# Moving the table chunks of the experts' stage, with the wide select in halves, and two subtractions of the opening

## The chip, the cores and the metric

The kernel runs on the 8 cores of one Trainium2 chip. Each core has a tensor engine (PE, with its weight loads PEld), a vector engine (DVE), a scalar engine (ACT), GpSimd (POOL) and a queue that issues DMAs (SP). Every engine works off its own list of instructions in order, and the engines wait for each other by semaphores. The metric is the device time of one execution in microseconds, that of the slowest core. The median of three runs of the kernel before is 370.92 us (370.51 to 370.98).

## The reference

Two transformer layers on a batch of 4 sequences of 512 tokens with 256 channels. Each layer computes `x + s * silu(f)`, where `s` is causal attention over 16 heads of the normed input and `f` a feed-forward part of the same input. In the first layer `f` is a mixture of seven routed experts (the best two of each token, by softmax) and a shared one. In the second layer the weights of `f` are looked up in a table of 16 numbers.

```python
# first layer, of every expert e
u = jnp.einsum('nh,ehi->eni', xt, Wup) + bup[:, None, :]
g = jax.nn.silu(jnp.einsum('eni,eij->enj', u, Wgate) + bgate[:, None, :]) * u
eo = jnp.einsum('enj,ejh->enh', g, Wdown) + bdown[:, None, :]
out = jnp.einsum('ne,enh->nh', probs, eo)
# second layer
def _ghost_linear(x, idx, lut):
    w = lut[idx]
    return jnp.einsum('bsh,oh->bso', x, w)
```

## The kernel before, in words

Two cores share a sequence. The stages follow each other on each core: an opening (norm, latents, routing logits), the heads of the first layer (to 157 us of the profile), the experts (to 250 us), the heads of the second layer, and a finish that multiplies by the looked-up weights. Every product is made exact in three passes: each operand has a high half, rounded by ACT, and a low half, the rest, by DVE or POOL (`matmul3`, lines 84 to 86).

**The table chunks.** The looked-up weights are 15 chunks of 288 columns, made beside the other stages: chunks 6, 7 and 8 in the experts' stage (`LUT_EXPERTS`). A chunk takes six steps. DVE makes the bits from the index (`lut_prepare`, lines 313 to 318, five instructions). POOL makes 8 leaves of the lowest bit (`lut_leaves`, line 327, eight instructions). DVE selects between leaves by the other bits with predicated copies (`lut_select`, line 350): the first level over four pairs, 1152 columns, then the later levels with 576 and 288 columns. ACT rounds the result (`lut_high`, line 355) and issues the DMA of the index two chunks on. POOL subtracts (`lut_low`, line 363). All chunks share one buffer of leaves and one of bits, so a chunk's leaves wait until the low half of the chunk before is done. A select waits for all eight leaves.

**The experts.** The list of each engine is written out by hand in places e = 0 to 8. On PE: the up product of expert e, the gate product of e-1, the down product of e-2. The gate product of an expert waits for the low half of the gated values of the expert before it (`glu_low`, line 1475) and for the low half of its up product (`up_low`, line 1447). On DVE a place is `up_low(e)`, `glu(e-1)` (line 1470), `scale(e)` (lines 1460 and 1462), `glu_low(e-1)`, and then the table steps. On POOL a place is the low half of the up weights of expert e+2, table steps, the low half of the gate weights of e+1 and that of the down weights of e, all by `low` (line 1301). ACT makes the high halves of the same weights (line 1391), rounds and applies silu. SP loads the next weights when POOL is done with those in the buffer. `chunk_of` says at which place a chunk starts: here chunk 6 at place 0, 7 at 2 and 8 at 4. Its bits come in that place, the leaves and the wide first level in the next, the later levels in the one after, and its high and low halves three places on.

After the last place come `closing.vector_weights` on DVE, the silu of the down products on ACT, and on DVE for each half of the channels a product (line 1497) and a sum (line 1499) that give the input of the second layer; PE's means wait for both sums.

**The opening.** DVE normalises the two halves of the tokens (line 471), then makes the latent key and value (line 644), then the two low halves of the normed input (line 475, after ACT's high halves, line 494), and goes on to the rotations of the first pair of heads (line 1074). PE's first keys wait for both low halves.

Of the kernel before, what the change touches and what calls it, by code (L numbers as in the profile page):

```python
# [72 lines left out]
HALVES = 2  # L73
# [266 lines left out]
def lut_select(nc, dve, g, lut, chunk, steps=FIRST_LEVEL + LATER_LEVELS):  # L340

    leaf, bits = g["leaf"], g["bits"]
    dve.wait_ge(lut.leaves_done, LUT_HALF * (chunk + 1))
    dve.wait_ge(lut.bits_done, LUT_PREPARED * (chunk + 1))
    for level, part in steps:
        pairs, gap, width = LUT_HALF >> level, 1 << (level - 1), part.stop - part.start
        at = leaf[:].rearrange("p (n two) c -> p n two c", n=pairs)
        mask = bits[:, level, :].unsqueeze(1).to_broadcast([P, width, LUT_CHUNK])
        wait(dve, lut.level_done, LUT_LEVELS * chunk + (level if level > 1 else 0))
        nc.vector.copy_predicated(at[:, part, 0, :], mask, at[:, part, gap, :]).then_inc(lut.level_done, width // 2 if level == 1 else 1)  # L350


def lut_high(nc, act, a, g, lut, chunk):
    act.wait_ge(lut.level_done, LUT_LEVELS * (chunk + 1))
    nc.scalar.activation(g["LH"][:, lut_columns(chunk)], g["leaf"][:, 0, :], ACT.Copy).then_inc(lut.hi, 1)  # L355
    if chunk + 2 < LUT_CHUNKS:
        load_index(act, a, g, lut, chunk + 2)


def lut_low(nc, pool, g, lut, chunk):  # L360
    cols = lut_columns(chunk)
    pool.wait_ge(lut.hi, chunk + 1)
    nc.gpsimd.tensor_tensor(g["LL"][:, cols], g["leaf"][:, 0, :], plain(g["LH"][:, cols]), ALU.subtract).then_inc(lut.lo, 1)  # L363
# [143 lines left out]
def start(nc, a, g, lut, staged, moe, st, k, scratch, banks, folds):  # L507
# [6 lines left out]
    norm = Norm(k, g, banks[1:3], banks[3:5], scratch)  # L514
# [104 lines left out]
    def vector(dve):  # L619
        def centred_low(h):  # L620
            dve.wait_ge(s.centred_hi, h + 1)
            nc.vector.tensor_tensor(CL[:, :, half(h)], g["GATE"][:, :, half(h)], plain(CH[:, :, half(h)]),
                                    ALU.subtract).then_inc(s.centred_lo, 1)
        nc.vector.memset(norm.eps[:], LN_EPS).then_inc(norm.sem.has_eps, 1)
        dve.wait_ge(s.const_made, 2)
        nc.vector.tensor_copy(g["ident_b"][:], g["ident"][:])
        norm.vector_centre(nc, dve, 0)
        centred_low(0)
        dve.wait_ge(s.w_hi, 1)
        nc.vector.tensor_tensor(WL[:], w[:], plain(WH[:]), ALU.subtract).then_inc(s.w_lo, 1)  # L630
        norm.vector_centre(nc, dve, 1)
        centred_low(1)
        dve.wait_ge(norm.sem.rstd_ready, HALVES)
        dve.wait_ge(s.q_ready, HALVES)
        nc.vector.scalar_tensor_tensor(out=QF[:], in0=q_ps[:], scalar=HD0 ** -0.5, in1=norm.rstd[:],
                                       op0=ALU.mult, op1=ALU.mult).then_inc(s.q_scaled, 1)
        dve.wait_ge(s.centred_lo, 2)
        norm.vector_normalise(nc, dve, 0)
        dve.wait_ge(s.q_hi, 1)
        nc.vector.tensor_tensor(st.QL[:, 0, :], QF[:], plain(st.QH[:, 0, :]), ALU.subtract).then_inc(s.q_lo, 1)  # L640
        folds.vector(nc, dve, 0, 0)
        norm.vector_normalise(nc, dve, 1)
        dve.wait_ge(s.k_ready, HALVES)
        nc.vector.tensor_tensor(KV[:], k_ps[:], norm.rstd[:], ALU.mult).then_inc(s.kv_ready, 1)
        for h in range(HALVES):
            norm.vector_low(nc, dve, h)
        dve.wait_ge(s.tables_loaded, 32)

    def vector_lookup(dve):
# [572 lines left out]
def experts(nc, a, g, lut, moe, st, ahead, later, own, above):  # L1222
# [1 line left out]

    X, XH, XL, GATE, ident = (g[i] for i in ("X", "XH", "XL", "GATE", "ident"))

    chunk_of = {2 * i: c for i, c in enumerate(LUT_EXPERTS)}
    SPREAD = 4
    with Stage(nc, "moe", last=True) as k:
        raw, loaded = moe.raw, moe.loaded  # L1230
# [65 lines left out]
        @block.gpsimd  # L1296
        def _(pool):
            def low(n, e):
                pool.wait_ge(w_hi[n], e + 1)
                wait(pool, used[n], uses(n) * (e - 1))  # L1300
                nc.gpsimd.tensor_tensor(lo[n][:, e % 2], raw[n][:, e % 2], plain(hi[n][:, e % 2]),  # L1301
                                        ALU.subtract).then_inc(w_lo[n], 1)
            for e in range(2):
                low("up", e)
                low("gate", e)
            for e in range(EXPERTS):
                if e + 2 < EXPERTS:
                    low("up", e + 2)
                if e - 3 in chunk_of:
                    lut_low(nc, pool, g, lut, chunk_of[e - 3])  # L1310
                if e - 1 in chunk_of:
                    lut_leaves(nc, pool, g, lut, chunk_of[e - 1])
                if e >= 1 and e + 1 < EXPERTS:
                    low("gate", e + 1)
                low("down", e)
            closing.gpsimd(pool)
            attention.gpsimd(pool)

# [67 lines left out]
        @block.scalar  # L1386
        def _(act):
            def high(n, e):
                act.wait_ge(loaded[n, e % 2], 16 * (e // 2 + 1))
                wait(act, used[n], uses(n) * (e - 1))  # L1390
                nc.scalar.activation(hi[n][:, e % 2], raw[n][:, e % 2], ACT.Copy).then_inc(w_hi[n], 1)  # L1391

            def up_high(e):
                act.wait_ge(s.up_ready, e + 1)
                wait(act, s.gate_ready, DC * (e - 1))
                for m in range(DC):
                    ins = nc.scalar.activation(UH[:, e % 2, m, :], ups[e % 2][:, m, :], ACT.Identity, bias=b_up[:, e, m:m + 1])
                ins.then_inc(s.up_hi, 1)

            def silu(e):  # L1400
                for m in range(DC):
                    act.wait_ge(s.gate_ready, DC * e + m + 1)
                    nc.scalar.activation(gate_ps[:, m, :], gate_ps[:, m, :], ACT.Silu, bias=b_gate[:, e, m:m + 1]).then_inc(s.silu_done, 1)  # L1403

            def glu_high(e):
                wait(act, s.down_ready, e - 1)
                for m in range(DC):
                    act.wait_ge(s.glu_done, DC * e + m + 1)
                    nc.scalar.activation(GH[:, e % 2, m, :], gate_ps[:, m, :], ACT.Copy).then_inc(s.glu_hi, 1)
            nc.scalar.preload_act_table_set(SILU)  # L1410
            for e in range(2):
                high("up", e)
                high("gate", e)
            act.wait_ge(s.attended, DC)
            nc.scalar.activation(att, attended_ps[:], ACT.Copy).then_inc(s.att_copied, 1)
            act.wait_ge(s.small_loaded, SMALL)
            for e in range(EXPERTS + 1):
                if e < EXPERTS:
                    up_high(e)
                if e - 3 in chunk_of:  # L1420
                    lut_high(nc, act, a, g, lut, chunk_of[e - 3])
                if e + 2 < EXPERTS:
                    high("up", e + 2)
                if e >= 1:
                    silu(e - 1)
                if e >= 1 and e + 1 < EXPERTS:
                    high("gate", e + 1)
                if e >= 1:
                    glu_high(e - 1)
                if e < EXPERTS:  # L1430
                    high("down", e)
            closing.scalar_weights(act)
            act.wait_ge(s.glu_done, DC * EXPERTS)
            for m in range(DC):
                act.wait_ge(s.down_ready, EXPERTS + m)
                nc.scalar.activation(GATE[:, m, :], down_ps[:, m, :], ACT.Silu).then_inc(s.gated, 1)
            closing.scalar(act)
            attention.scalar(act)

        @block.vector  # L1440
        def _(dve):
# [33 lines left out]
                    V.tensor_tensor(GL[:, e % 2, m, :], gate_ps[:, m, :], plain(GH[:, e % 2, m, :]), ALU.subtract).then_inc(s.glu_lo, 1)  # L1475
            dve.wait_ge(s.turned, 1)
            V.tensor_copy(probT[:], turn_ps).then_inc(s.turn_copied, 1)
            for e in range(EXPERTS + 1):
                if e < EXPERTS:
                    up_low(e)  # L1480
                if e >= 1:
                    glu(e - 1)
                if e < EXPERTS:
                    scale(e)
                if e >= 1:
                    glu_low(e - 1)
                if e - 2 in chunk_of:
                    lut_select(nc, dve, g, lut, chunk_of[e - 2], LATER_LEVELS)
                if e in chunk_of:
                    lut_prepare(nc, dve, g, lut, chunk_of[e])  # L1490
                if e - 1 in chunk_of:
                    lut_select(nc, dve, g, lut, chunk_of[e - 1], FIRST_LEVEL)
            closing.vector_weights(dve)
            dve.wait_ge(s.att_copied, 1)
            for m in range(DC):
# [456 lines left out]
```

## Time and profile before

| | |
|---|---|
| median of three runs | 370.92 us |
| the profiled execution | 370.78 us |
| its span, first to last instruction, slowest core (core 0) | 368.8 us |
| spans of the eight cores | 364.6 to 368.8 us |
| PE busy | 321.1 us, 87% |
| DVE busy | 277.5 us, 75% |
| ACT busy | 221.8 us, 60% |
| POOL busy | 160.6 us, 44% |
| granted clock of TensorE, mean | 0.974 |

All times that follow are microseconds from the first instruction of core 0 in the profiled execution, where no other core is named. A line of a timeline gives start, duration, engine, source line, operation, tiles, shapes and a count; where equal instructions follow each other they are merged and the duration is that of all. The idle time of the engine before the first, and what ended it, stand in brackets. Successive instructions of DVE and ACT overlap by some 0.09 us in these records.

### The profile page before, as it was taken

The numbers are of one execution on the slowest core, as the hardware profiler recorded it, in microseconds if no ns is written. First come the engines' busy times: TensorE is split into PE (matmuls) and PEld (weight loads), VectorE is DVE, ScalarE is ACT, GpSimd is POOL, SyncE is SP. The second block draws the span as 40 slices with busy tenths as digits, with TensorE's granted clock in tenths as the row PEclk, the third lists the DMA queues.
The fourth block names the chain that finished last, engine by engine and source line by source line (L and its number), as shares of the span: only waits on it lengthen the run. The fifth ranks groups of instructions, "written<-read, shape, count | busy, mean of one in ns | idle before, by whom it ended". The sixth has DMA issues, their size and how long they took to land. (4 is left out here: it accounts for less than half of the span.)

```text
span 368.8 us, 5882 instructions; the slowest of 8 cores (364.6 to 368.8 us)
## 1 busy us (share of the span) xinstructions
PE 321.1 (87%) x1786; PEld 231.1 (63%) x1786; DVE 277.5 (75%) x605; ACT 221.8 (60%) x569; POOL 160.6 (44%) x190
## 2 busy tenths in 40 slices
PE   7779889988889899688699699997978988889796
PEld 5565556655555566476488478775755655556695
DVE  2697988889878868108987979665987798887443
ACT  3644667665657565455556345556675888888442
POOL 1048345669686882156739384200020244444200
PEclk9989999999999999989899879999999999999998
DMA  6620212303151011045662856223500011110000
GB/s 186 204 73 1 72 32 86 101 19 100 34 183 48 1 45 46 1 139 200 173 194 82 205 75 171 53 71 88 184 2 0 16 30 32 32 32 14 16 0 31
DMA packets 16983, 28.33 MB, mean 77 GB/s; under 512 B 3156, under 2 KB 9520, under 8 KB 16824
## 3 DMA queue, kind: packets, MB, share of 16 engines
q1 hardware_dynamic: 15080, 26.04, 24.7%
q10 hardware_dynamic: 1872, 1.92, 2.2%
q8 instruction: 15, 0.25, 0.3%
q14 instruction: 16, 0.13, 0.1%
HBM read 27.63 MB, written 0.32 MB: 76 GB/s over the span
## 5 line engine op out<-in xcount | busy, mean ns | idle before, releaser
L350 DVE COPY_PREDICATED all_lut_leaf<-all_lut_bits,all_lut_leaf 128x576 f32<-128x576 uint8 (+2 forms) x50 | 60.2, 1215 | 10.1 <-POOL all_lut_leaf L327 5.8
L327 POOL TENSOR_SCALAR all_lut_leaf<-all_lut_bit,all_lut_steps,all_lut_table 128x288 f32<-128x288 int32 x96 | 54.7, 586 | 28.3 <-issue 19.3
L1005 ACT ACTIVATE hd_probs<-all_banks,hd_negmax 128x128 f32<-128x128 f32 (+3 forms) x64 | 33.3, 526 | 14.1 <-DVE hd_negmax L1095 13.8
L1014 ACT ACTIVATE hd_probsT<-hd_t_ps 128x128 f32<-128x128 f32 (+1 forms) x64 | 24.7, 427 | 15.1 <-PE hd_t_ps L919 15.1
L1095 DVE TENSOR_REDUCE hd_negmax<-all_banks 128x1 f32<-128x128 f32 (+3 forms) x64 | 28.3, 481 | 2.6 <-PE all_banks L897 1.5
L363 POOL TENSOR_TENSOR all_lut_weights_lo<-all_lut_leaf,all_lut_weights_hi 128x288 fp32r<-128x288 f32 x15 | 12.3, 822 | 40.9 <-ACT all_lut_weights_hi L355 40.9
L919 PE MATMUL hd_t_ps<-all_identity,hd_probs 128*128 128x128 f32 x160 | 23.6, 277 | 3.8 <-ACT hd_probsT L1014 3.7
L1189 POOL TENSOR_TENSOR head_outputs<-head_outputs_unsplit,head_outputs 128x512 fp32r<-128x512 f32 (+1 forms) x14 | 17.2, 1229 | 19.8 <-ACT head_outputs L1020 19.5
L1005 ACT ACTIVATE hd_probs<-hd_s_ps,hd_negmax 128x512 f32<-128x512 f32 x16 | 11.0, 688 | 24.2 <-DVE hd_negmax L1095 23.9
L919 PEld LDWEIGHTS hd_t_ps<-all_identity,hd_probs 128*128 128x128 f32 x160 | 17.5, 141 | 11.5 <-ACT hd_probs L1005 6.2
L84 PE MATMUL moe_gate_ps<-moe_UH,moe_hi_gate 128*128 128x512 f32 x32 | 14.5, 453 | 8.4 <-DVE moe_GL L1475 8.3
L927 PE MATMUL hd_o_ps<-hd_probsT,at0i_V 128*64 128x512 f32 (+3 forms) x128 | 19.0, 439 | 0.7 <-ACT hd_probsT L1014 0.7
L895 PE MATMUL all_banks<-at0i_KE,hd_QE 128*128 128x128 f32 (+2 forms) x48 | 15.2, 436 | 2.2 <-DVE folded L423 1.5
L1301 POOL TENSOR_TENSOR moe_lo_up<-at_moe_raw_up,moe_hi_up 128x512 fp32r<-128x512 f32 x8 | 10.5, 1313 | 14.9 <-ACT moe_hi_up L1391 14.9
L1403 ACT ACTIVATE moe_gate_ps<-moe_gate_ps,moe_b_gate 128x512 f32<-128x512 f32 x16 | 10.5, 661 | 9.9 <-PE moe_gate_ps L86 9.5
L1014 ACT ACTIVATE probsT<-moe_up_ps 128x256 f32<-128x256 f32 (+1 forms) x32 | 14.6, 481 | 2.6 <-PE moe_up_ps L919 2.1
L919 PE MATMUL moe_up_ps<-all_identity,hd_probs 128*128 128x128 f32 x96 | 15.9, 277 | 0.1
L927 PEld LDWEIGHTS hd_o_ps<-hd_probsT,at0i_V 128*64 128x64 f32 x128 | 8.5, 136 | 12.1 <-issue 10.0
L1301 POOL TENSOR_TENSOR moe_lo_down<-at_moe_raw_down,moe_hi_down 128x512 fp32r<-128x512 f32 x8 | 10.4, 1294 | 13.0 <-ACT moe_hi_down L1391 13.0
L1185 POOL TENSOR_TENSOR hd_QE<-all_gate,hd_RS 64x512 f32<-64x512 f32 x7 | 10.6, 1520 | 11.5 <-DVE hd_RS L1077 10.4
L1077 DVE STREAM_SHUFFLE hd_RS<-hd_RS 128x512 f32<-128x512 f32 (+1 forms) x24 | 15.2, 633 | 0.0
L919 PEld LDWEIGHTS moe_up_ps<-all_identity,hd_probs 128*128 128x128 f32 x96 | 11.0, 141 | 6.2 <-issue 3.5
(347 smaller groups left out, 1020.4 us busy)
## 6 DMA issues: line engine op xcount, KB each, us to landing
weights_to_fold<-in_fold SPq DMA_DIRECT2D x8, 640.0 KB, 4.5
at0i_stage_fold<-in_fold SPq DMA_DIRECT2D x8, 448.0 KB, 5.0
at_moe_raw_up<-in_w_up SPq DMA_DIRECT2D x8, 256.0 KB, 5.2
at_moe_raw_gate<-in_w_gate SPq DMA_DIRECT2D x8, 256.0 KB, 5.1
at_moe_raw_down<-in_w_down SPq DMA_DIRECT2D x8, 256.0 KB, 3.0
all_lut_index<-in_index ACTq DMA_DIRECT2D x13, 144.0 KB, 3.1
head_outputs_unsplit<-inv_sums SPq DMA_DIRECT2D x14, 128.0 KB, 3.4
at0i_stage_plain<-in_plain SPq DMA_DIRECT2D x8, 192.0 KB, 5.1
```

The lines of the kernel that those rows point to most:

```text
L84: nc.tensor.matmul(out, w_hi, x_hi, start=first, stop=False)
L327: nc.gpsimd.tensor_scalar(g["leaf"][:, i, :], g["bit0"][:], g["steps"][:, i:i + 1], g["table"][:, 2 * i:2 * i + 1], ALU.mult, ALU.add).the ...
L350: nc.vector.copy_predicated(at[:, part, 0, :], mask, at[:, part, gap, :]).then_inc(lut.level_done, width // 2 if level == 1 else 1)
L895: nc.tensor.matmul(out, q[:, p % 2, i * P:(i + 1) * P], kk[:, p % st.kbuf, 0:SEES[i] * P], start=True, stop=False)
L919: mm = nc.tensor.transpose(t_ps[i % 2][:, j * P:(j + 1) * P], PR[:, h % BACK, starts[i] + j, :], ident[:])
L927: mm = nc.tensor.matmul(o_ps[e * LAT:(e + 1) * LAT, FIRST[j] * P:NQ], st.V[:, j, :], PT[:, e, j, FIRST[j] * P:NQ], start=j == 0, stop=j == ...
L1005: nc.scalar.activation(PR[:, h % BACK, starts[i]:starts[i + 1], :], score(h, i).rearrange("p (j n) -> p j n", j=SEES[i]), ACT.Exp, bias=NM ...
L1014: nc.scalar.activation(PT[:, h % 2, 0:SEES[i], i * P:(i + 1) * P], t_ps[i % 2][:, 0:SEES[i] * P].rearrange("p (j n) -> p j n", j=SEES[i]), ...
L1077: nc.vector.stream_shuffle(RS[:, r % 2, 0:cols], RS[:, r % 2, 0:cols], SWAP).then_inc(s.rp_turned, 1)
L1095: nc.vector.tensor_reduce(NM[:, h % BACK, i:i + 1], score(h, i), AX.X, ALU.max, negate=True).then_inc(s.max_done, 1)
L1189: nc.gpsimd.tensor_tensor(st.outs.lo[:, p, :], scaled(p), plain(st.outs.hi[:, p, :]), ALU.subtract).then_inc(s.o_lo, 1)
L1301: nc.gpsimd.tensor_tensor(lo[n][:, e % 2], raw[n][:, e % 2], plain(hi[n][:, e % 2]), ALU.subtract).then_inc(w_lo[n], 1)
```

## The change

The first level of the select is cut into its left pairs (leaves 0 to 3) and its right pairs (leaves 4 to 7), 576 columns each. The chunks start at places -1, 2 and 5, so they lie three places apart. The bits of chunk 6 and its leaves stand ahead of place 0, on DVE after the copy of the router's probabilities, on POOL after the fourth weight half. Of each chunk the left half comes one place after its bits, the right half two, the later levels three, the high and low halves four; those of chunk 8 stand behind the loop, on ACT behind the last silu and on POOL at the end. In the opening the two low halves go ahead of the latent key and value.

```diff
--- before.py
+++ after.py
@@ -640,10 +640,10 @@
         nc.vector.tensor_tensor(st.QL[:, 0, :], QF[:], plain(st.QH[:, 0, :]), ALU.subtract).then_inc(s.q_lo, 1)
         folds.vector(nc, dve, 0, 0)
         norm.vector_normalise(nc, dve, 1)
+        for h in range(HALVES):
+            norm.vector_low(nc, dve, h)
         dve.wait_ge(s.k_ready, HALVES)
         nc.vector.tensor_tensor(KV[:], k_ps[:], norm.rstd[:], ALU.mult).then_inc(s.kv_ready, 1)
-        for h in range(HALVES):
-            norm.vector_low(nc, dve, h)
         dve.wait_ge(s.tables_loaded, 32)
 
     def vector_lookup(dve):
@@ -1224,7 +1224,7 @@
 
     X, XH, XL, GATE, ident = (g[i] for i in ("X", "XH", "XL", "GATE", "ident"))
 
-    chunk_of = {2 * i: c for i, c in enumerate(LUT_EXPERTS)}
+    chunk_of = {3 * i - 1: c for i, c in enumerate(LUT_EXPERTS)}
     SPREAD = 4
     with Stage(nc, "moe", last=True) as k:
         raw, loaded = moe.raw, moe.loaded
@@ -1303,16 +1303,19 @@
             for e in range(2):
                 low("up", e)
                 low("gate", e)
+            lut_leaves(nc, pool, g, lut, LUT_EXPERTS[0])
             for e in range(EXPERTS):
                 if e + 2 < EXPERTS:
                     low("up", e + 2)
-                if e - 3 in chunk_of:
-                    lut_low(nc, pool, g, lut, chunk_of[e - 3])
-                if e - 1 in chunk_of:
+                if e - 4 in chunk_of:
+                    lut_low(nc, pool, g, lut, chunk_of[e - 4])
+                if e >= 1 and e - 1 in chunk_of:
                     lut_leaves(nc, pool, g, lut, chunk_of[e - 1])
                 if e >= 1 and e + 1 < EXPERTS:
                     low("gate", e + 1)
                 low("down", e)
+            lut_low(nc, pool, g, lut, LUT_EXPERTS[-1])
+            pool.wait_ge(lut.lo, LUT_EXPERTS[-1] + 1)
             closing.gpsimd(pool)
             attention.gpsimd(pool)
 
@@ -1417,8 +1420,8 @@
             for e in range(EXPERTS + 1):
                 if e < EXPERTS:
                     up_high(e)
-                if e - 3 in chunk_of:
-                    lut_high(nc, act, a, g, lut, chunk_of[e - 3])
+                if e - 4 in chunk_of:
+                    lut_high(nc, act, a, g, lut, chunk_of[e - 4])
                 if e + 2 < EXPERTS:
                     high("up", e + 2)
                 if e >= 1:
@@ -1434,6 +1437,7 @@
             for m in range(DC):
                 act.wait_ge(s.down_ready, EXPERTS + m)
                 nc.scalar.activation(GATE[:, m, :], down_ps[:, m, :], ACT.Silu).then_inc(s.gated, 1)
+            lut_high(nc, act, a, g, lut, LUT_EXPERTS[-1])
             closing.scalar(act)
             attention.scalar(act)
 
@@ -1475,6 +1479,7 @@
                     V.tensor_tensor(GL[:, e % 2, m, :], gate_ps[:, m, :], plain(GH[:, e % 2, m, :]), ALU.subtract).then_inc(s.glu_lo, 1)
             dve.wait_ge(s.turned, 1)
             V.tensor_copy(probT[:], turn_ps).then_inc(s.turn_copied, 1)
+            lut_prepare(nc, dve, g, lut, LUT_EXPERTS[0])
             for e in range(EXPERTS + 1):
                 if e < EXPERTS:
                     up_low(e)
@@ -1484,12 +1489,14 @@
                     scale(e)
                 if e >= 1:
                     glu_low(e - 1)
-                if e - 2 in chunk_of:
-                    lut_select(nc, dve, g, lut, chunk_of[e - 2], LATER_LEVELS)
+                if e - 3 in chunk_of:
+                    lut_select(nc, dve, g, lut, chunk_of[e - 3], LATER_LEVELS)
                 if e in chunk_of:
                     lut_prepare(nc, dve, g, lut, chunk_of[e])
+                if e - 2 in chunk_of:
+                    lut_select(nc, dve, g, lut, chunk_of[e - 2], (FIRST_RIGHT,))
                 if e - 1 in chunk_of:
-                    lut_select(nc, dve, g, lut, chunk_of[e - 1], FIRST_LEVEL)
+                    lut_select(nc, dve, g, lut, chunk_of[e - 1], (FIRST_LEFT,))
             closing.vector_weights(dve)
             dve.wait_ge(s.att_copied, 1)
             for m in range(DC):
```

## Rows read from the trace of the kernel before

**Rows 1.** Windows: length, busy of PE, PEld, DVE, ACT, POOL, PE clock, DMA share, GB/s.

```profile
178.10:182.60 4.50, 4.50 (x13) 3.14 (x13) 4.50 (x3) 1.26 (x3) 3.25 (x3) 0.62 0.48 124
213.10:216.40 3.30, 3.30 (x10) 2.56 (x9) 2.00 (x4) 1.27 (x3) 2.61 (x3) 0.50 0.92 100
```

**Rows 2.** Waits of the stretch 156 to 250: total us, times, longest.

```profile
PE moe_gate_ps L84 <- DVE moe_GL L1475: 8.3, 3, 3.8
```

**Rows 3.** Timeline of PE: start, duration, instruction; in brackets idle time and releaser.

```profile
178.06 0.47 PE L84 MATMUL moe_gate_ps<-moe_UH,moe_hi_gate 128*128 128x512 f32 x1 [3.80 <-DVE moe_GL L1475]
...
210.70 0.77 PE L84 MATMUL moe_gate_ps<-moe_UH,moe_hi_gate 128*128 128x512 f32 x1 [3.64 <-DVE moe_GL L1475]
```

**Rows 4.** Timeline of DVE, places 0 and 1 of the experts.

```profile
166.91 1.41 DVE L1447 SCALAR_TENSOR_TENSOR moe_UL<-all_banks,moe_b_up,moe_UH 128x512 fp32r<-128x512 f32 x2 [7.83 <-ACT moe_UH L1397]
168.24 1.40 DVE L1460 TENSOR_SCALAR moe_UP<-all_banks,moe_b_up 128x512 f32<-128x512 f32 x2
169.56 0.98 DVE L313 CAST all_lut_bits<-all_lut_index 128x288 uint8<-128x288 int32 x1
...
173.27 1.40 DVE L1447 SCALAR_TENSOR_TENSOR moe_UL<-moe_up_ps,moe_b_up,moe_UH 128x512 fp32r<-128x512 f32 x2
```

**Rows 5.** Timeline of POOL, the same places.

```profile
163.48 1.31 POOL L1301 TENSOR_TENSOR moe_lo_gate<-at_moe_raw_gate,moe_hi_gate 128x512 fp32r<-128x512 f32 x1
169.08 1.30 POOL L1301 TENSOR_TENSOR moe_lo_up<-at_moe_raw_up,moe_hi_up 128x512 fp32r<-128x512 f32 x1 [4.29 <-ACT moe_hi_up L1391]
...
173.02 4.59 POOL L327 TENSOR_SCALAR all_lut_leaf<-all_lut_bit,all_lut_steps,all_lut_table 128x288 f32<-128x288 int32 x8
```

**Rows 6.** Timeline of DVE, the wide selects of chunks 7 and 8, and place 7.

```profile
199.77 6.26 DVE L350 COPY_PREDICATED all_lut_leaf<-all_lut_bits,all_lut_leaf 128x1152 f32<-128x1152 uint8 x1 [2.60 <-issue]
...
220.49 3.75 DVE L350 COPY_PREDICATED all_lut_leaf<-all_lut_bits,all_lut_leaf 128x1152 f32<-128x1152 uint8 x1 [0.26 <-issue]
...
231.69 1.41 DVE L1447 SCALAR_TENSOR_TENSOR moe_UL<-moe_up_ps,moe_b_up,moe_UH 128x512 fp32r<-128x512 f32 x2 [0.85 <-ACT moe_UH L1397]
```

**Rows 7.** Timeline of POOL at those selects.

```profile
199.64 1.29 POOL L1301 TENSOR_TENSOR moe_lo_gate<-at_moe_raw_gate,moe_hi_gate 128x512 fp32r<-128x512 f32 x1
...
203.40 1.29 POOL L1301 TENSOR_TENSOR moe_lo_gate<-at_moe_raw_gate,moe_hi_gate 128x512 fp32r<-128x512 f32 x1
...
221.61 1.29 POOL L1301 TENSOR_TENSOR moe_lo_down<-at_moe_raw_down,moe_hi_down 128x512 fp32r<-128x512 f32 x1
```

**Rows 8.** Timeline of DVE in the first heads: a 576-column select with POOL idle.

```profile
80.86 0.79 DVE L350 COPY_PREDICATED all_lut_leaf<-all_lut_bits,all_lut_leaf 128x576 f32<-128x576 uint8 x1
```

**Rows 9.** Timeline of ACT, place 1.

```profile
172.22 0.65 ACT L1391 ACTIVATE moe_hi_gate<-at_moe_raw_gate 128x512 fp32r<-128x512 f32 x1
```

**Rows 10.** Timeline of POOL, core 7, place 0.

```profile
170.18 1.27 POOL L1301 TENSOR_TENSOR moe_lo_up<-at_moe_raw_up,moe_hi_up 128x512 fp32r<-128x512 f32 x1 [5.66 <-ACT moe_hi_up L1391]
```

**Rows 11.** Timelines of DVE, PE and POOL, the experts' end and a low half of a chunk.

```profile
247.70 0.68 DVE L1497 TENSOR_TENSOR all_gate<-all_gate,beside_folds 128x512 f32<-128x512 f32 x1
248.42 0.69 DVE L1499 TENSOR_TENSOR all_x<-all_gate,all_x 128x512 f32<-128x512 f32 x1
...
249.25 1.10 PE L452 MATMUL moe_gate_ps<-all_x,all_ones 128*128 128x256 f32 x4 [0.88 <-DVE all_x L1499]
...
232.07 0.81 POOL L363 TENSOR_TENSOR all_lut_weights_lo<-all_lut_leaf,all_lut_weights_hi 128x288 fp32r<-128x288 f32 x1 [2.42 <-ACT all_lut_weights_hi L355]
```

**Rows 12.** Timelines of DVE, ACT and PE, the opening.

```profile
17.02 0.69 DVE L644 TENSOR_TENSOR st_KV<-all_banks,st_rstd 128x512 f32<-128x512 f32 x1
17.62 1.28 DVE L475 TENSOR_TENSOR all_normed_lo<-all_gate,all_normed_hi 128x512 fp32r<-128x512 f32 x2
18.82 0.68 DVE L1074 TENSOR_TENSOR hd_RS<-all_banks,at0i_sin 128x512 f32<-128x512 f32 x1
...
17.13 0.63 ACT L494 ACTIVATE all_normed_hi<-all_gate 128x512 fp32r<-128x512 f32 x1 [0.99 <-DVE all_gate L471]
...
25.31 0.73 PE L895 MATMUL all_banks<-at0i_KE,hd_QE 128*128 128x128 f32 x2 [1.55 <-DVE folded L423]
```

## The prediction

> **What bounds the kernel now.** I read the spans of the cores first, then the waits of the experts' stage, then its timelines engine by engine, then windows over its idle stretches. The stage lasts from 157 to 250, and its end sets what follows. In the list of waits the reader is to see one line: PE's gate products wait 8.3 us for `glu_low` on DVE, three times [rows 2]. Two are long: 3.80 us before the gate product of expert 1 and 3.64 before that of expert 4 [rows 3]. After both the granted clock is down, to 0.62 over 4.5 us and to 0.50, the lower of TensorE's two levels, over 3.3 us [rows 1]: 4.5 x 0.38 + 3.3 x 0.50 = 3.4 us more.
>
> DVE is late in both places because of POOL. In place 0 the bits of chunk 6 start at 169.56, a cast that takes 0.98, and `up_low` of expert 1 comes at 173.27 [rows 4]. POOL meanwhile subtracts weights from 169.08 [rows 5]. In place 3 the wide select of chunk 7 takes 6.26 us, from 199.77 to 206.03. POOL runs four subtractions without a gap from 199.64, and the last starts at 203.40 and lasts 1.29, so ends at 204.69. The select ends 1.34 after that. The wide select of chunk 8 takes 3.75, to 224.24; POOL's last subtraction there ends at 222.90, again 1.34 before [rows 6, 7]. With POOL idle a select of 576 columns takes 0.79 [rows 8]. So **a predicated copy that comes behind a run of POOL's subtractions waits for the end of the run**, whatever its width, and only then spends its own columns. That is what the change must be measured by.
>
> **The change, part by part.**
>
> *Bits of chunk 6 ahead of place 0.* Five DVE instructions leave the stretch 169.56 to 173.27. They go to where DVE idles 7.83 us before 166.91 [rows 4]. Even at their slow price (3.7 us) they fit: cost nothing.
>
> *Leaves of chunk 6 ahead of place 0.* POOL's fourth weight half ends at 163.48 + 1.31 = 164.79 and POOL then idles 4.29. The eight leaves take 4.59 [rows 5], so they end at 169.4, and the low half of the up weights of expert 2 starts 0.3 later than its 169.08. The up product that needs it starts at about 171.3 (a reading by PE's order, 12 matmuls ahead of it), so 0.6 is left. SP's next loads move by the same 0.3, with no one waiting.
>
> *The left half of chunk 6 in place 0.* This takes the place of the bits on DVE. `scale(0)` ends at 168.24 + 1.40 = 169.64, so the copy comes to the port at about 169.6, and POOL has started its subtraction at 169.36: POOL is first by 0.2 to 0.3. Its run then is up 2, down 0, up 3, gate 2, spaced 1.26. The last needs ACT's high half, done at 172.22 + 0.65 = 172.87 [rows 9], and would start at 173.1, so the run holds, by 0.2, and ends at 169.36 + 4 x 1.26 = 174.4. The wide select took 1.34 behind a run; half of its columns is 0.65 (0.79 alone, less the 0.12 by which starts overlap). The copy ends at 175.05. `up_low` of expert 1, queued behind it on DVE, starts at 175.0 where it started at 173.27: **+1.7**, and the gate product of expert 1 with it. Bounds: -2.6 if DVE is first (`up_low` at 170.7, when ACT is done), +1.7 if the run holds.
>
> *The right half, place 1.* POOL has by then one subtraction, and the gate product is already released; 0.8 us of DVE time beside PE's work. Nothing.
>
> *Chunk 7 in place 3.* Low half of chunk 6, leaves of chunk 7 and the four subtractions stand on POOL as before, all 1.7 later. The left half ends 0.65 behind the run instead of 1.34: 0.69 back, so `up_low` of expert 4 and the gate product behind it come at 210.70 + 1.7 - 0.69 = 211.7. The idle time shrinks to 3.64 - 0.69 = 2.95, since PE too comes 1.7 later. I leave the low clock at its cost (bounds -1.7 to +1 us: the two rows of windows).
>
> *Chunk 8 in place 6.* Its left half comes behind a run of two subtractions, as the wide select did in place 5. There it stood over work that PE did not wait for; now it ends close to `up_low` of expert 7 (231.69, which waited 0.85 for ACT [rows 6]), and no up product follows on PE to cover a delay. Between 0 and 1.0; I take +0.5. The later levels in place 8 delay the closing weights by some 1.3 (576 and 288 columns), behind which DVE waits for ACT's last silu in any case.
>
> *High and low half of chunk 8 behind the loop.* On ACT it is one rounding ahead of a table load whose users wait for DVE anyway. On POOL the 0.81 us subtraction [rows 11] is new company for DVE's last four instructions. It is released at about 248.0, while the product of 247.70 holds the port, and gets it when that ends at 248.38. The sum of 248.42, which reads two tiles of SBUF and for which PE waits (249.25) [rows 11], then waits for POOL. Bounds 0 and 0.8; I take **+0.5**, as part of POOL's time overlaps.
>
> *The opening.* `vector_low` of the second half waits for ACT's high half, 17.13 + 0.63 = 17.76. Before, the latent product filled DVE from 17.02 to 17.71; now the first low half does so to 17.67, DVE waits until 17.8, and the product comes behind: the rotation moves from 18.82 to 18.98, **+0.16**. PE's keys start 0.4 earlier, but DVE runs on without a gap to the first scores, which wait for DVE (25.31) [rows 12]. Bounds -0.1 to +0.2.
>
> *Index loads.* Those of chunks 9 and 10 are issued later on ACT's queue, that of 10 at 248; their bits are made in the next heads. Nothing.
>
> Sum: 1.7 - 0.69 + 0.5 + 0.5 + 0.16 = +2.2. Against the profiled execution, 370.78 (span 368.8 and 2.0 around it, 0.14 under the median), that is **373.0**.
>
> **The rivals.** *The halves get in between subtractions.* The cast of rows 4 did: it ended at 170.54, 0.16 after a subtraction ended at 170.38 with the next one due [rows 4, 5]. If a 576-column copy can do this too, the left half of chunk 6 ends at 171.25, `up_low` starts 2.0 earlier, and the idle time before the gate product of expert 1 falls to 1.8; the 3.64 goes, and the two low-clock stretches with them: -2.0 - 3.64 - 3.4 + 0.7 for the two last terms = -8.3, 362.4. Against it: two selects that missed four run-inner boundaries [rows 6, 7]. For it: those had twice the columns, and no row shows this width behind subtractions. The Trainium skill, "SBUF — State Buffer", section "Who interferes with whom", says of the port pair that DVE and GpSimd share: "Whoever issues first gets the shared pair for the whole instruction; the other fully blocks." By that rule a copy waits for one instruction, not for a run, and the time would be this rival's; rows 6 and 7 show otherwise, with 4 x 1.29 us waited. I give it 0.15.
>
> *DVE is first in place 0.* The margin is 0.2 to 0.3, and POOL's start hangs on a load: on core 7 that subtraction starts only at 170.18 [rows 10]. Where DVE is first, `up_low` starts 2.6 earlier, the idle time of 3.80 falls to 1.2 and its low clock (1.7) is saved: -4.3, with -0.7 in place 3 and the three late terms of +1.16: -3.8, 367.0. But the slowest core counts, and on the cores whose load comes early POOL is first. 0.10.
>
> *The run breaks at its last link* (margin 0.2): the copy gets in at 173.1, `up_low` at 173.8, +0.5 instead of +1.7. 371.8. 0.12.
>
> *The change does nothing that counts*, the two idle times only trading places: within 0.2%. 0.03.
>
> **How the numbers follow.** The forecast has 0.60. Its own spread is -1.7 to +1.6 by the clock, the places 6 and 8 and the opening: 371.3 to 374.6. About 0.2% (0.74 us) is what a measurement of this kernel can tell from no change, so "same" is 370.2 to 371.7. Faster: 0.15 + 0.10 = 0.25. Same: 0.03, half of the broken run and 0.04 of the forecast's edge: 0.13. Slower 0.62. The range takes in the second rival and leaves the first out: 367.0 to 374.6; the forecast's own range is 371.3 to 374.6.
>
> **What would show it.** Right: in place 0 a 576-column copy of 5 us and more that ends some 0.65 after POOL's fourth subtraction; PE's wait before the gate product of expert 1 at 5 us or more; another such copy in place 3 with a wait of about 3; POOL's last subtraction of the stage between DVE's product and sum, with PE's means later by 0.5. Wrong: copies near 0.8 or ending inside a run, or a first gate wait under 3.8. The opening step is wrong if the first scores come earlier than 25.31. The place 6 step is wrong if PE's wait before the gate product of expert 7 is not longer than before.

## The result, and the profile after

The changed kernel takes 373.14 us (median of 20 executions) where the kernel before takes 370.67 in the same comparison: the ratio is **1.0062, 95% interval 1.0043 to 1.0081**, slower by 2.3 us. Executions in which the cores of a die ran at a lower clock, two of these 20, count in the median and not in the ratio. The forecast was 373.0.

The profiled execution is one of the shorter ones of the changed kernel (371.42 us, span 369.4), so its span lies only 0.6 above that of before, and another core is the slowest. The spans of the cores, first to last instruction, with the mean granted clock:

```profile
core 0: 366.1 us, clock 0.981
core 1: 368.9 us, clock 0.977
...
core 5: 369.4 us, clock 0.958
core 6: 369.4 us, clock 0.963
core 7: 367.5 us, clock 0.959
```

What took place is clearer by place than by span. The timeline of PE on core 5, the gate products of experts 1, 4 and 7 (to be read against [rows 3]; idle time and its releaser in brackets):

```profile
180.39 0.77 PE L84 MATMUL moe_gate_ps<-moe_UH,moe_hi_gate 128*128 128x512 f32 x1 [5.17 <-DVE moe_GL L1479]
...
210.84 0.47 PE L84 MATMUL moe_gate_ps<-moe_UH,moe_hi_gate 128*128 128x512 f32 x1 [0.81 <-DVE moe_GL L1479]
...
234.55 0.47 PE L84 MATMUL moe_gate_ps<-moe_UH,moe_hi_gate 128*128 128x512 f32 x1 [1.16 <-DVE moe_GL L1479]
```

The same on core 1:

```profile
180.55 0.77 PE L84 MATMUL moe_gate_ps<-moe_UH,moe_hi_gate 128*128 128x512 f32 x1 [5.89 <-DVE moe_GL L1479]
...
212.66 0.47 PE L84 MATMUL moe_gate_ps<-moe_UH,moe_hi_gate 128*128 128x512 f32 x1 [2.93 <-DVE moe_GL L1479]
```

On these two cores the wait before expert 1 has grown, the one before expert 4 has shrunk. The cause in place 0 stands in the timelines of DVE and POOL on core 5 (against [rows 4, 5]):

```profile
169.00 1.40 DVE L1464 TENSOR_SCALAR moe_UP<-all_banks,moe_b_up 128x512 f32<-128x512 f32 x2
170.32 5.39 DVE L350 COPY_PREDICATED all_lut_leaf<-all_lut_bits,all_lut_leaf 128x576 f32<-128x576 uint8 x1
175.61 1.39 DVE L1451 SCALAR_TENSOR_TENSOR moe_UL<-moe_up_ps,moe_b_up,moe_UH 128x512 fp32r<-128x512 f32 x2
```

```profile
165.52 4.52 POOL L327 TENSOR_SCALAR all_lut_leaf<-all_lut_bit,all_lut_steps,all_lut_table 128x288 f32<-128x288 int32 x8
170.01 1.29 POOL L1301 TENSOR_TENSOR moe_lo_up<-at_moe_raw_up,moe_hi_up 128x512 fp32r<-128x512 f32 x1
...
173.78 1.28 POOL L1301 TENSOR_TENSOR moe_lo_gate<-at_moe_raw_gate,moe_hi_gate 128x512 fp32r<-128x512 f32 x1
```

A copy that takes 0.79 us alone [rows 8] takes 5.39. POOL's four subtractions run without a gap from 170.01 to 175.06, and the copy ends 0.65 behind them, at 175.71. Cores 1, 3, 4, 5 and 6 show this (5.39 to 5.62 us; PE then waits 5.17 to 5.89). On the other three the copy was not held to the end: 0.82 on core 0, 0.81 on core 7, 1.93 on core 2, with waits of 1.70, 1.25 and 2.18 before expert 1. Core 0, DVE, then POOL:

```profile
171.22 0.82 DVE L350 COPY_PREDICATED all_lut_leaf<-all_lut_bits,all_lut_leaf 128x576 f32<-128x576 uint8 x1 [1.05 <-POOL all_lut_leaf L327]
```

```profile
171.58 1.55 POOL L1301 TENSOR_TENSOR moe_lo_up<-at_moe_raw_up,moe_hi_up 128x512 fp32r<-128x512 f32 x1 [0.40 <-ACT moe_hi_up L1394]
```

Here the weights came late, POOL waited 0.40 for ACT's high half, and DVE was first; on core 7 likewise. All five held cores have longer spans (368.9 to 369.4) than these three (366.1 to 368.0).

In place 3 the left half of chunk 7 comes behind POOL's run on every core. On core 1 (DVE, then POOL) it is held to the end, as on cores 0, 2, 3 and 7 (5.62 to 5.66):

```profile
202.33 5.65 DVE L350 COPY_PREDICATED all_lut_leaf<-all_lut_bits,all_lut_leaf 128x576 f32<-128x576 uint8 x1 [2.50 <-POOL all_lut_leaf L327]
```

```profile
202.26 1.30 POOL L1301 TENSOR_TENSOR moe_lo_gate<-at_moe_raw_gate,moe_hi_gate 128x512 fp32r<-128x512 f32 x1
...
206.01 1.29 POOL L1301 TENSOR_TENSOR moe_lo_gate<-at_moe_raw_gate,moe_hi_gate 128x512 fp32r<-128x512 f32 x1
```

On core 5 the fourth subtraction has to wait 0.24 for ACT, and the copy gets in ahead of it (DVE, then POOL), as on cores 4 and 6:

```profile
201.78 4.39 DVE L350 COPY_PREDICATED all_lut_leaf<-all_lut_bits,all_lut_leaf 128x576 f32<-128x576 uint8 x1 [2.52 <-POOL all_lut_leaf L327]
```

```profile
204.19 1.29 POOL L1301 TENSOR_TENSOR moe_lo_up<-at_moe_raw_up,moe_hi_up 128x512 fp32r<-128x512 f32 x1
205.73 1.55 POOL L1301 TENSOR_TENSOR moe_lo_gate<-at_moe_raw_gate,moe_hi_gate 128x512 fp32r<-128x512 f32 x1 [0.24 <-ACT moe_hi_gate L1394]
```

The end of the stage on core 5, DVE, then POOL (against [rows 11]): the low half of chunk 8 stands over the last product and the last sum, which takes 1.16 instead of 0.69.

```profile
245.51 0.68 DVE L1504 TENSOR_TENSOR all_gate<-all_gate,beside_folds 128x512 f32<-128x512 f32 x1
246.22 1.16 DVE L1506 TENSOR_TENSOR all_x<-all_gate,all_x 128x512 f32<-128x512 f32 x1
```

```profile
245.81 1.03 POOL L363 TENSOR_TENSOR all_lut_weights_lo<-all_lut_leaf,all_lut_weights_hi 128x288 fp32r<-128x288 f32 x1 [10.33 <-ACT all_lut_weights_hi L355]
```

The granted clock is low after a long wait of PE, as before, though not after every one (see below). Windows of core 6 after its wait before expert 1, columns as in [rows 1]:

```profile
180.40:184.00 3.60, 3.35 (x8) 2.70 (x9) 2.70 (x5) 1.29 (x3) 2.14 (x2) 0.50 0.56 71
184.00:188.00 4.00, 4.00 (x9) 1.83 (x8) 1.82 (x3) 2.10 (x5) 0.57 (x1) 0.72 0.73 268
```

A quantity for the whole stage helps below: from the first gate product of expert 0 to PE's means. Over the eight cores it is 77.5 to 80.8 us before and 76.5 to 81.4 after, with means of 79.1 and 79.0. So in this one execution the stage is not longer on the whole. The slowest core, core 5, takes 78.3 us for it, less than core 0 before (80.8), and loses its time behind it. The two stretches from PE's means to the end, of core 5 after (121.9 us, granted clock 0.95) and of core 0 before (119.5 us, 0.99), columns as in [rows 1]:

```profile
247.50:369.40 121.90, 106.38 (x713) 81.75 (x713) 86.32 (x222) 80.36 (x213) 29.00 (x39) 0.95 0.14 36
249.25:368.80 119.55, 101.90 (x713) 77.76 (x713) 86.80 (x222) 80.27 (x214) 29.11 (x39) 0.99 0.13 37
```

The rows of the places show what the change did there; the 2.3 us are a difference of many executions, and this profile alone doesn't add up to them.

### The profile page after: what moved, and what is told of

The parts are those of the page before. It is cut to its first block and busy times, and to the rows that moved or that the text cites. A ratio compares the mean times of both kernels' runs of the same rounds, so it can differ in the third digit from the quotient of the medians.

```text
span 369.4 us, 5885 instructions; the slowest of 8 cores (366.1 to 369.4 us)
## 1 busy us (share of the span) xinstructions
PE 325.1 (88%) x1786; PEld 234.9 (64%) x1786; DVE 277.6 (75%) x608; ACT 221.7 (60%) x569; POOL 161.0 (44%) x190
## 5 line engine op out<-in xcount | busy, mean ns | idle before, releaser
L350 DVE COPY_PREDICATED all_lut_leaf<-all_lut_bits,all_lut_leaf 128x576 f32<-128x576 uint8 (+2 forms) x53 | 61.2, 1165 | 10.1 <-POOL all_lut_leaf L327 8.7
L363 POOL TENSOR_TENSOR all_lut_weights_lo<-all_lut_leaf,all_lut_weights_hi 128x288 fp32r<-128x288 f32 x15 | 12.5, 835 | 51.2 <-ACT all_lut_weights_hi L355 51.2
L84 PE MATMUL moe_gate_ps<-moe_UH,moe_hi_gate 128*128 128x512 f32 x32 | 13.7, 429 | 7.2 <-DVE moe_GL L1479 7.1
L1406 ACT ACTIVATE moe_gate_ps<-moe_gate_ps,moe_b_gate 128x512 f32<-128x512 f32 x16 | 10.6, 661 | 9.8 <-PE moe_gate_ps L86 9.5
L1185 POOL TENSOR_TENSOR hd_QE<-all_gate,hd_RS 64x512 f32<-64x512 f32 x7 | 10.7, 1529 | 12.2 <-DVE hd_RS L1077 11.1
```

The costliest lines, as they stand in the source:

```text
L84: nc.tensor.matmul(out, w_hi, x_hi, start=first, stop=False)
```

## The experiments

The theory: a predicated copy that comes behind POOL's subtractions is held for as long as POOL leaves no gap between them, and this sets the time. The rival: the time comes from the rest (the places of the chunks, the opening, the closing half). Ratios are against the kernel before.

**1. POOL waits for the left half.**

```diff
             lut_leaves(nc, pool, g, lut, LUT_EXPERTS[0])
+            pool.wait_ge(lut.level_done, LUT_LEVELS * LUT_EXPERTS[0] + 1)
...
                     lut_leaves(nc, pool, g, lut, chunk_of[e - 1])
+                    pool.wait_ge(lut.level_done, LUT_LEVELS * chunk_of[e - 1] + 1)
```

> The changed kernel, but POOL waits behind the leaves of each of the three chunks until DVE has done the left half. Theory (a predicated copy is held to the end of POOL's run, and this makes the time): the copies in places 0 and 3 take 0.8 us on all cores instead of 4.4 to 5.6; PE's wait before the gate product of expert 1 falls from 5.2 to 5.9 on the held cores to 1 to 2, that before expert 4 from 2.9 to about 1; the time is 365 to 368, a ratio to the kernel before of about 0.985 to 0.993. Rival (the time comes from the other parts, the place of the chunks, the opening, the closing half): the copies shorten, POOL's halves come later and the waits stay or move to POOL; the ratio stays at 1.006.

Measured: 363.07 us, ratio **0.9771 (0.9736 to 0.9807)**. DVE, then PE, of the slowest core:

```profile
170.58 0.82 DVE L350 COPY_PREDICATED all_lut_leaf<-all_lut_bits,all_lut_leaf 128x576 f32<-128x576 uint8 x1 [1.05 <-POOL all_lut_leaf L327]
...
197.30 0.83 DVE L350 COPY_PREDICATED all_lut_leaf<-all_lut_bits,all_lut_leaf 128x576 f32<-128x576 uint8 x1 [2.52 <-POOL all_lut_leaf L327]
```

```profile
172.90 0.47 PE L84 MATMUL all_banks<-all_normed_hi,moe_hi_up 128*128 128x512 f32 x1 [1.56 <-POOL moe_lo_up L1301]
177.21 0.47 PE L84 MATMUL moe_gate_ps<-moe_UH,moe_hi_gate 128*128 128x512 f32 x1 [1.28 <-DVE moe_GL L1481]
```

The copies of places 0 and 3 take 0.81 to 0.83 on every core, the wait before expert 4 is gone, and that before expert 1 is at most 1.28. What it costs is seen too: POOL's first subtraction now comes late, and PE waits up to 1.58 before the up product of expert 2. The gain, 10.8 us against the changed kernel by the ratios (1.0062 - 0.9771, times 370.7), is more than was expected (5 to 8). Two parts were set too low. The waits fell further than the 1 to 2 us before expert 1 and the 1 before expert 4 that were expected. And the clock came back: the granted clock is 1.00 through the stage, as in this window of the same core,

```profile
180.00:188.00 8.00, 8.00 (x31) 5.47 (x30) 6.68 (x13) 2.84 (x6) 2.58 (x2) 1.00 0.84 274
```

so the steps from the gate product of expert 1 to that of expert 2 take 10.5 to 10.6 us on all cores, where the changed kernel's held cores took 11.8 to 13.1. The stage takes 70.2 to 72.5. On core 1 it falls from 81.4 to 70.6: 8.7 us are waits of the gate products (5.89 to 0.50, 2.93 to none, 1.16 to 0.82), and 1.7 is the shorter step behind the wait before expert 1.

**2. A gap between POOL's subtractions.** Each one waits until the one ahead is complete.

```diff
             def low(n, e):
                 pool.wait_ge(w_hi[n], e + 1)
                 wait(pool, used[n], uses(n) * (e - 1))
+                for name, count in before_it[-1:]:
+                    pool.wait_ge(w_lo[name], count)
+                before_it.append((n, e + 1))
```

> The changed kernel, but each of POOL's subtractions of weights waits for the one before it to be complete, so that a short gap stands at every boundary of a run. The order of work is the same and a run is hardly longer. Theory (what holds a copy is that POOL leaves no gap): a copy comes in at the first boundary, so it takes about 1.9 us (the rest of one subtraction of 1.29 and 0.65 of its own) instead of 4.4 to 5.6; PE's waits before expert 1 and expert 4 fall to 1 to 2; the time is 366 to 369, a ratio of 0.987 to 0.996. Rival (the copy is held until POOL has nothing ready to do, gap or none): the copies stay at 5.4 us or grow by the gaps, and the ratio at 1.006 or over.

Measured: 366.79 us, ratio **0.9856 (0.9815 to 0.9898)**. Core 1, DVE, then POOL:

```profile
171.35 1.87 DVE L350 COPY_PREDICATED all_lut_leaf<-all_lut_bits,all_lut_leaf 128x576 f32<-128x576 uint8 x1 [1.61 <-POOL all_lut_leaf L327]
```

```profile
171.27 1.28 POOL L1306 TENSOR_TENSOR moe_lo_up<-at_moe_raw_up,moe_hi_up 128x512 fp32r<-128x512 f32 x1
172.70 1.65 POOL L1306 TENSOR_TENSOR moe_lo_down<-at_moe_raw_down,moe_hi_down 128x512 fp32r<-128x512 f32 x1
174.51 1.30 POOL L1306 TENSOR_TENSOR moe_lo_up<-at_moe_raw_up,moe_hi_up 128x512 fp32r<-128x512 f32 x1 [0.17 <-POOL moe_lo_down L1306]
```

The order of the work is untouched and POOL does nothing less, yet the copy is through at the first boundary, on all eight cores and in places 0, 3 and 6 (1.86 to 1.91 us). So what holds it is the missing gap. PE's wait before expert 1 is 2.15 to 2.17, a little over what was expected, and that before expert 4 is gone. After this same wait the step to expert 2 takes 12.0 to 12.1 us on six cores and 10.6 on cores 5 and 7.

**3. Narrower copies.** The left half as two copies of 288 columns.

```diff
+            nc.vector.copy_predicated(at[:, 0:1, 0, :], one, at[:, 0:1, gap, :])
+            nc.vector.copy_predicated(at[:, 1:2, 0, :], one, at[:, 1:2, gap, :]).then_inc(lut.level_done, 1)
```

> The changed kernel, but the left half of each of the three chunks is done by two copies of 288 columns instead of one of 576. Theory (a copy is held to the end of POOL's run whatever its width): on the held cores the first copy of 288 columns takes about 5.1 us and ends 0.35 behind the run, the second about 0.5 behind it; PE's wait before the gate product of expert 1 stays at 5.2 to 6.1. Rival (only wide copies miss the boundaries): the first copy ends inside the run after 0.5 to 1.7 us, and the wait falls to 1 to 3.

Measured (one execution, 376.53 us; one is too few to compare times), core 1, DVE, then POOL:

```profile
170.12 5.28 DVE L352 COPY_PREDICATED all_lut_leaf<-all_lut_bits,all_lut_leaf 128x288 f32<-128x288 uint8 x1 [1.04 <-POOL all_lut_leaf L327]
175.31 0.47 DVE L353 COPY_PREDICATED all_lut_leaf<-all_lut_bits,all_lut_leaf 128x288 f32<-128x288 uint8 x1
```

```profile
170.05 1.29 POOL L1306 TENSOR_TENSOR moe_lo_up<-at_moe_raw_up,moe_hi_up 128x512 fp32r<-128x512 f32 x1
...
173.79 1.27 POOL L1306 TENSOR_TENSOR moe_lo_gate<-at_moe_raw_gate,moe_hi_gate 128x512 fp32r<-128x512 f32 x1
```

Half the columns, the same hold: the first copy ends 0.34 behind the run (175.40 against 175.06). Seven cores show 5.09 to 5.30 and waits of 5.44 to 5.96; on core 7 POOL came late and DVE was first. In place 3 the first copy takes 5.32 to 5.34 on all eight. Width is not what decides.

**4. Place 0 alone**: the first of the two added lines of experiment 1, without the second.

> The changed kernel, but POOL waits for the left half of chunk 6 alone (place 0); places 3 and 6 stay as changed. Theory: place 0 is as in the kernel where POOL waits for all three (PE's wait before the gate product of expert 1 at 0 to 1.3 instead of 5.2 to 5.9), while the copy in place 3 is held to the end of its run (4.4 to 5.6 us) and PE waits 2.95 before expert 4; against that kernel (ratio 0.977) this costs the 2.95, about 0.4 in place 6 and up to 2 us of low clock: ratio 0.986 to 0.992. So place 0 would be worth some 5 to 7 us against the changed kernel (1.006). Rival (one place alone sets the time, or the wait moves): the ratio is within 0.003 of 0.977 or of 1.006.

Measured: 368.79 us, ratio **0.9914 (0.9873 to 0.9956)**. DVE, then PE, of the slowest core:

```profile
170.37 0.81 DVE L350 COPY_PREDICATED all_lut_leaf<-all_lut_bits,all_lut_leaf 128x576 f32<-128x576 uint8 x1
...
195.95 5.65 DVE L350 COPY_PREDICATED all_lut_leaf<-all_lut_bits,all_lut_leaf 128x576 f32<-128x576 uint8 x1 [2.51 <-POOL all_lut_leaf L327]
```

```profile
206.27 0.48 PE L84 MATMUL moe_gate_ps<-moe_UH,moe_hi_gate 128*128 128x512 f32 x1 [2.94 <-DVE moe_GL L1480]
```

So the held copy of place 0 is worth 0.0148 x 370.7 = 5.5 us and that of places 3 and 6 another 0.0143 x 370.7 = 5.3: both places count. By the intervals of the three ratios, which come from three sets of executions, each of the two is uncertain by some 2 us. Place 3 costs PE 2.93 to 2.97 of waiting, and the step from the gate product of expert 4 to that of 5 takes 10.0 on six cores and 9.8 on a seventh instead of 8.4.

**5. The kernel before, with the same wait of POOL.**

```diff
                 if e - 1 in chunk_of:
                     lut_leaves(nc, pool, g, lut, chunk_of[e - 1])
+                    pool.wait_ge(lut.level_done, LUT_LEVELS * chunk_of[e - 1] + 2)
```

> The kernel before, but POOL waits behind the leaves of each chunk until DVE has done the wide select of that chunk. Theory: the wide selects take 1.5 us instead of 3.75 to 6.26; PE's wait before the gate product of expert 4 falls from 3.64 to at most 1; the one before expert 1 (3.80 on the slowest core, where the bits of chunk 6 stand on DVE ahead of its work for expert 1) stays at 1.7 to 4; the time is 364 to 367, a ratio of 0.983 to 0.991, so that what the change moves (bits and leaves of chunk 6 ahead, halves) is worth 2 to 4 us beside the 0.977 once nothing is held. Rival (the halves and the early bits bring nothing by themselves): the ratio is 0.977, as in the changed kernel with the same wait.

Measured: 366.06 us, ratio **0.9845 (0.9801 to 0.9890)**. DVE, then PE, of the slowest core:

```profile
200.69 1.49 DVE L350 COPY_PREDICATED all_lut_leaf<-all_lut_bits,all_lut_leaf 128x1152 f32<-128x1152 uint8 x1 [2.58 <-issue]
```

```profile
179.00 0.47 PE L84 MATMUL moe_gate_ps<-moe_UH,moe_hi_gate 128*128 128x512 f32 x1 [3.82 <-DVE moe_GL L1476]
```

The wide select falls from 6.26 [rows 6] to 1.49 and the wait before expert 4 goes; the one before expert 1 stays (0.81 to 4.27, expected 1.7 to 4). This one the change takes away, with its bits and leaves ahead of place 0, as experiment 1 shows. With no copy held, what the change moves is worth the difference of the two kernels, 0.9845 - 0.9771 = 0.0074 or 2.7 us. The two were timed in different sets, and their intervals overlap at their ends (0.9801 and 0.9807), so this size is not well known.

**6. The closing low half**: POOL waits for DVE's last sums ahead of it.

```diff
+            pool.wait_ge(s.added, DC)
             lut_low(nc, pool, g, lut, LUT_EXPERTS[-1])
```

> The changed kernel, but POOL waits for DVE's two last sums before the low half of chunk 8. Theory (POOL's 0.81 us subtraction stands between DVE's last product and last sum): the last sum takes 0.69 us instead of 1.16 and PE's means follow 0.14 behind it as before, so the stage ends 0.47 earlier; the subtraction comes behind the sum and nobody waits for it. Rival (the sum is longer for another reason, or the subtraction then delays the next heads): the sum stays at 1.16, or a wait for POOL's low half appears behind the means. The copies of places 0 and 3 stay as they are.

Measured (profiled execution 372.99 us), DVE, then POOL of the slowest core:

```profile
250.63 0.69 DVE L1507 TENSOR_TENSOR all_x<-all_gate,all_x 128x512 f32<-128x512 f32 x1
```

```profile
251.40 0.80 POOL L363 TENSOR_TENSOR all_lut_weights_lo<-all_lut_leaf,all_lut_weights_hi 128x288 fp32r<-128x288 f32 x1 [11.53 <-DVE all_x L1507]
```

The sum takes 0.69 on all cores, 0.47 less, and POOL's half comes behind it. So little doesn't show in the time of one execution; it shows in the rows. Nothing behind pays for it: from PE's means to the end seven cores take 119.3 to 119.5 us, one 120.7.

**7. The opening as before**, the rest as changed.

> The changed kernel with its opening as before (the latent product ahead of both low halves). Theory: PE's idle time before the first scores goes from 1.75 back to 1.55 on all cores; nothing else changes; 0.2 us, which the time of a whole run can't show. Rival (the opening is worth more, by what it sets off behind): the end of the first heads moves by over 0.5 against the first scores.

Measured (profiled execution 374.11 us): PE's first scores on core 0, of the changed kernel and then of this one:

```profile
25.28 0.80 PE L895 MATMUL all_banks<-at0i_KE,hd_QE 128*128 128x128 f32 x2 [1.75 <-DVE folded L423]
```

```profile
24.97 0.49 PE L895 MATMUL all_banks<-at0i_KE,hd_QE 128*128 128x128 f32 x2 [1.56 <-DVE folded L423]
```

PE's idle time there is 1.72 to 1.77 on the cores of the changed kernel and 1.55 to 1.59 before and here. Whether something beyond these 0.2 us hangs on it, the rows don't settle.

**8. All three mended**: experiments 1, 6 and 7 in one kernel.

> The changed kernel with POOL's wait for the left half in all three places, POOL's low half of chunk 8 behind DVE's last sums, and the opening as before. Theory: the sum of the three: ratio 0.977 less 0.7 us, so 0.973 to 0.978; the last sum takes 0.69, PE's idle time before the first scores is 1.55. Rival (the late low half delays the next heads, or the opening pays behind): ratio 0.979 or more.

Measured: 362.64 us, ratio **0.9740 (0.9703 to 0.9777)**, faster than both kernels by more than the interval; against experiment 1 the 0.003 lie within the intervals. The stage takes 69.8 to 71.0. DVE, then PE, of the slowest core:

```profile
239.01 0.69 DVE L1509 TENSOR_TENSOR all_x<-all_gate,all_x 128x512 f32<-128x512 f32 x1
```

```profile
239.84 1.96 PE L452 MATMUL moe_gate_ps<-all_x,all_ones 128*128 128x256 f32 x8 [0.87 <-DVE all_x L1509]
```

## Why the prediction was right, and where it was not

*The mechanism* held. The copy in place 0 ends 0.65 behind POOL's run, as worked out, and experiments 2 and 3 show that the missing gap holds it and its width doesn't matter. `up_low(1)` starts 6.42 behind the first gate product on core 5 (175.61 - 169.19), and 4.84 on core 0 before (173.27 - 168.43), from whose rows the term was taken: +1.6 for the +1.7 of the sum.

*But not on all cores*. Three of eight escaped in place 0, core 0 among them: cores 0 and 7 as the second rival described it (a late load, DVE first, a wait of 1.2; measured 1.70 and 1.25), core 2 as the first rival did (in behind one subtraction, a wait of 2.18). On these the prediction's own signs of being wrong appeared. And the held cores started from other waits: theirs grew by 1.7 (core 1) to 3.4 us (core 5), so +1.7 is right for a core that waited as long before as core 0 did. The forecast stood because the slowest core counts: in the changed kernel and in experiments 3, 6 and 7 every core that waited over 4 us before expert 1 has a longer span than every core that did not.

*Place 3*: a wait of 2.95 was worked out, and 2.92 to 2.97 were measured on cores 0 to 3. On core 7 it is 2.17, and on cores 4 to 6 0.80 to 0.95, since ACT's high half came late and broke the run; the prediction took the run there as unbroken on every core. The kernel before had one such core already: on core 7 the fourth subtraction waited 0.55, the wide select took 5.01, and PE waited 1.19.

*Leaves ahead of place 0*, costed at nothing with 0.6 to spare: true on cores 3 to 6. They were worked out to end at 169.4 and end at 169.3 on core 3, but at 170.0 to 171.2 on the others, where POOL's fourth weight half came later. On cores 0, 1 and 2 DVE itself waits 1.04 to 1.07 for them ahead of the copy. On core 1 POOL's subtraction starts 1.9 after ACT's half is done, and PE waits 0.61 for it before the up product of expert 2. The waits of 0.66 on core 2 and 1.29 on core 0 there go with a late high half of ACT; before, core 2 waited 0.61 at that point without the leaves.

*Place 6*: the term of +0.5 was mis-sized; PE's wait before expert 7 went from 0.82 to 1.12 to 1.18, +0.34. *The closing half*: +0.47 for +0.5. *The opening*: the rotations start 1.87 behind ACT's second high half on core 0 (18.80 - 16.93) instead of 1.69 (18.82 - 17.13), +0.18 for +0.16; on core 0 the first scores did not come later in absolute time (25.28 for 25.31), so the bound named for this step was badly chosen: it compares two executions, whose starts differ by more than the step.

*The low clock* was left at its cost, and this was the weakest step. In the profiled executions the step after the wait before expert 4 lost 1.6 to 2.8 us on six cores before. After, cores 1 and 3, held in both places, waited 2.93 and 2.92 there and lost nothing (8.4 and 8.5 us), while in experiments 3 and 6 some cores lost in both places (12.3 to 12.5 us from the gate product of expert 1 to the next, 11.1 to 11.2 from that of expert 4). So with nearly the same waits the stage of a core held in both places takes 79.5 to 84.5 us in these three kernels. Experiment 2 shows the same with one wait: equal waits, and a step of 10.6 or 12.1. What decides whether the clock falls after a wait stays open.

*The sum*, +2.2, met the measured +2.3, and part of that is luck. On core 1, which before waited much as core 0 did (4.21 and 3.60), the stage grew by 1.3 us (80.04 to 81.38): 2.5 more up to the gate product of expert 1, 0.7 less up to that of expert 4, 1.6 less behind it, where the clock stayed up, 0.3 and 0.5 more in place 6 and at the end, and 0.2 in between. The +2.3 is a difference of medians over many executions, and the traces of experiments 3 and 6 show that the clock falls in different places in different executions.

*The first rival*, halves that get in between subtractions, fell for the cores that set the time: experiment 3 refutes its point about width. It did take place on core 2. The Trainium skill, "SBUF — State Buffer", section "Who interferes with whom", lets the engine that issues first hold the shared pair for one whole instruction. With gaps that is what is seen: 1.87 us, the rest of one subtraction and the copy. Without gaps the traces differ on most cores, four instructions or 5.39, and the measurement decides. What the prediction said this rival would be worth came out well: with both waits and both low clocks gone it gave 362.4, and experiment 1, where no copy is held, took 363.07.

## What to carry to other kernels

Where DVE's predicated copies and POOL's tensor-tensor instructions meet, price the copy at the whole gapless run of POOL that it may come behind, whatever its width; cutting it narrower doesn't let it in earlier. Give POOL one wait on that copy, or a wait on its own last result between instructions, ahead of any rearrangement: here one such line was worth 5.7 us in the kernel before, and two of them turned a change that lost 2.3 us into one that gains 8.5. And read every core: the slowest one of the next execution may be one that showed nothing in this.

## What was not expected of the hardware

A gap of 0.17 us between POOL's instructions lets a waiting copy in each time, and 0.13 sufficed (core 6 of the changed kernel, place 3). Yet a few boundaries without a visible gap let one through: core 2 of the changed kernel, DVE, then POOL,

```profile
170.49 1.93 DVE L350 COPY_PREDICATED all_lut_leaf<-all_lut_bits,all_lut_leaf 128x576 f32<-128x576 uint8 x1 [1.07 <-POOL all_lut_leaf L327]
```

```profile
170.46 1.29 POOL L1301 TENSOR_TENSOR moe_lo_up<-at_moe_raw_up,moe_hi_up 128x512 fp32r<-128x512 f32 x1
171.70 1.83 POOL L1301 TENSOR_TENSOR moe_lo_down<-at_moe_raw_down,moe_hi_down 128x512 fp32r<-128x512 f32 x1
```

where the copy ends 0.68 behind the first subtraction (172.42 against 171.75). Over place 0 of the changed kernel and of experiments 3, 6 and 7, 32 cores in all, this is so on five; on another five DVE was first, and on 22 the copy was held to the end. What sets the five apart stays open. The price of the low clock was the other surprise. Between the changed kernel and experiment 1 the stage of core 1 fell by 10.8 us, more than its two waits (5.89 + 2.93 = 8.8); that of core 3, which had lost less to the clock and now waits 1.55 for POOL, fell by 7.8, less than its two (8.3).
